# Spacing out the comparisons of the next tile, and moving TensorE's sums of their matches closer behind them, in a relational graph layer

## The diff under test

VectorE's eight comparisons for the next tile stand behind the one-hot matrices of chunks 48, 52, ... 76 of the tile in place of 76, 78, ... 90. TensorE's eight sums stand behind the aggregations of chunks 46, 50, ... 74 in place of 70, 72, ... 84. The count moves from chunk 94 to 82 and the weights from 96 to 86. The instructions themselves and their number are unchanged, and so is everything from `PE_ROWS` (108) on.

```diff
@@ -31,12 +31,13 @@
 LO_AHEAD = 4
 UP = 6
 CMAX = 12
-PE_CMP = 70
+CMP_STEP = 4
+PE_CMP = 46
 DVE_READ = 36
 DVE_SEG = 40
-DVE_CMP = 76
-DVE_SUM = 94
-DVE_W = 96
+DVE_CMP = 48
+DVE_SUM = 82
+DVE_W = 86
@@ -722,8 +723,8 @@
                 if t + 1 < NTL:
-                    if PE_CMP <= k < PE_CMP + 2 * NCMP and k % 2 == 0:
-                        sum_matches(t + 1, (k - PE_CMP) // 2)
+                    if PE_CMP <= k < PE_CMP + CMP_STEP * NCMP and (k - PE_CMP) % CMP_STEP == 0:
+                        sum_matches(t + 1, (k - PE_CMP) // CMP_STEP)
@@ -1106,8 +1107,8 @@
-                    if DVE_CMP <= k < DVE_CMP + 2 * NCMP and k % 2 == 0:
-                        compare(t + 1, (k - DVE_CMP) // 2)
+                    if DVE_CMP <= k < DVE_CMP + CMP_STEP * NCMP and (k - DVE_CMP) % CMP_STEP == 0:
+                        compare(t + 1, (k - DVE_CMP) // CMP_STEP)
```

More of the change, by code:

```diff
@@ L253, in gnn @@
         assert TC % GC == 0 and SB % 8 == 0 and DVE_CMP > PE_CMP
-        assert PE_CMP + 2 * NCMP <= DVE_SUM < PE_ROWS and DVE_ADD >= 2 * GC + 8 and DVE_ADD < PC
+        assert PE_CMP + CMP_STEP * NCMP <= DVE_SUM < PE_ROWS and DVE_SEG < DVE_CMP and DVE_ADD >= 2 * GC + 8 and DVE_ADD < PC
         rows_in = sem("rows_in")
```

## The program it belongs to

```python
def _L0_gnn_ref(x, edge_index, edge_type, W_rel, W_root, bias, W_res, b_res, gamma, beta):
    N, F_in = x.shape                                  # 6250 nodes, 128 features
    R = W_rel.shape[0]                                 # 65 relations
    src, dst = (edge_index[0], edge_index[1])          # 200000 edges, sorted by dst
    seg = dst * R + edge_type
    msrc = x[src]
    sums = jax.ops.segment_sum(msrc, seg, num_segments=N * R).reshape(N, R, F_in)
    cnt = jax.ops.segment_sum(jnp.ones_like(seg, dtype=x.dtype), seg, num_segments=N * R).reshape(N, R, 1)
    agg = sums / jnp.maximum(cnt, 1.0)
    conv = jnp.einsum('nri,rio->no', agg, W_rel) + x @ W_root + bias
    h = conv + x @ W_res + b_res
    # batch norm over the nodes with gamma and beta, then relu
    ...
x = _layernorm(x + _L0_gnn_ref(...), axis=-1)
```

## Where the time went without the edit

| | |
|---|---|
| median of 3 runs | 2265.22 us (2262.27 to 2266.84) |
| profiled execution, its own time | 2267.18 us |
| span in the profile | 2265.5 us |
| mean granted TensorE clock | 0.914 |
| TensorE matmul busy | 1996.5 us (88%) |
| TensorE weight load busy | 1859.0 us (82%) |
| VectorE busy | 1461.1 us (64%) |
| ScalarE busy | 876.7 us (39%) |
| GpSimd busy | 1485.1 us (66%) |

### One profiled run, no edit

How to read it: one execution, slowest core, us unless ns; L and a number is a source line. 1 busy time by engine, 2 the same in 40 slices (tenths; PEclk the granted TensorE clock), 3 DMA queues, 4 the chain that set the end, 5 groups by cost and what they waited for, 6 DMA issues and landing times.

```text
span 2265.5 us, 33732 instructions
## 1 busy us (share of the span) xinstructions
PE 1996.5 (88%) x11218; PEld 1859.0 (82%) x11218; DVE 1461.1 (64%) x2539; ACT 876.7 (39%) x1648; POOL 1485.1 (66%) x1583
## 2 busy tenths in 40 slices
PE   5879989979987998987997998997998898898897
PEld 3869969968987987986995996995998797897797
DVE  8756757656665666655665675765665676765556
ACT  4424424423433433432442442442442343443243
POOL 6756766765775775774775676776676577677450
PEclk9889989979987989987998999987999898998899
DMA  8734444443443453453443453453344344344333
GB/s 273 188 75 96 111 93 96 111 90 80 110 106 72 99 113 82 108 111 70 100 110 79 98 114 86 101 112 88 87 111 98 81 108 106 86 105 106 71 82 115
DMA packets 246495, 233.77 MB, mean 103 GB/s; under 512 B 27097, under 2 KB 241795, under 8 KB 245683
## 3 DMA queue, kind: packets, MB, share of 16 engines
q0 software_dynamic: 223392, 203.98, 40.5%
q1 hardware_dynamic: 22931, 27.60, 3.9%
HBM read 218.68 MB, written 12.80 MB: 102 GB/s over the span
## 4 chain that ended last, share of the span: by engine, by line
PE 79%; DVE 12%; DMA 4%; POOL 2%; issue 2%; ACT 0%; SPq 0%; DVEq 0%; ACTq 0%; POOLq 0%
PE tb L685 35%; PE ps L656 32%; DVE same L974 6%; PE tb L585 5%; PE ps L660 4%; DVE onehot L1035 4%; DMA xg<-xtab,srcT 3%; POOL xg L546 2%; POOL wsb L536 1%; DMA wsb<-in_x_dram,srcT 0%; DVE same L1226 0%; DVE tmph L1057 0%; ACT agg L786 0%; PE tb L634 0%; DVE H L1062 0%
## 5 line engine op out<-in xcount | busy, mean ns | idle before, releaser
L546 POOL DMA_INDIRECT xg<-xtab,srcT x1548 | 1457.6, 942 | 699.1 <-PE ps L660 404.6
L1035 DVE TENSOR_SCALAR onehot<-iota,segT,vT 128x456 fp32r<-128x456 f32 x1563 | 1122.0, 744 | 740.2 <-PE ps L660 723.3
L786 ACT ACTIVATE agg<-ps 128x390 f32 (+1 forms) x1563 | 833.4, 535 | 1328.0 <-PE ps L660 1247.0
L656 PE MATMUL ps<-onehot,xg 128*128 128x390 f32 (+1 forms) x3126 | 1219.6, 477 | 48.6 <-DMA xg<-xtab,srcT 31.4
L685 PE MATMUL tb<-agg,wsb 128*128 128x216 f32 (+1 forms) x4290 | 1002.2, 363 | 2.2 <-ACT agg L786 1.9
L685 PEld LDWEIGHTS tb<-agg,wsb 128*128 128x128 f32 x4290 | 729.2, 192 | 4.9 <-ACT agg L786 3.4
L656 PEld LDWEIGHTS ps<-onehot,xg 128*128 128x128 f32 x3126 | 640.2, 207 | 99.9 <-DMA xg<-xtab,srcT 49.3
L660 PEld LDWEIGHTS ps<-onehot,xg 128*128 128x128 f32 x2930 | 610.6, 208 | 6.9 <-issue 1.7
L660 PE MATMUL ps<-onehot,xg 128*128 128x66 f32 x2930 | 595.5, 203 | 0.0
L585 PE MATMUL tb<-same,identb 128*128 128x512 bf16 x416 | 134.1, 455 | 189.6 <-DVE same L974 189.6
L585 PEld LDWEIGHTS tb<-same,identb 128*128 128x128 bf16 x416 | 36.0, 107 | 256.8 <-DVE same L974 222.5
(11 more groups left out here) (128 smaller groups left out, 342.1 us busy)
## 6 DMA issues: line engine op xcount, KB each, us to landing
xg<-xtab,srcT POOLq DMA_INDIRECT x1548, 2.7
xtab<-agg SPq DMA_DIRECT2D x4, 1536.0 KB, 5.6
hinit<-H SPq DMA_DIRECT2D x1, 3125.0 KB, 10.7
agg<-in_x_dram SPq DMA_DIRECT2D x4, 768.0 KB, 7.6
out_dram<-agg SPq DMA_DIRECT2D x6, 448.0 KB, 3.0
dsth<-in_dst_dram SPq DMA_DIRECT2D x23, 64.0 KB
eth<-in_edge_type_dram SPq DMA_DIRECT2D x23, 64.0 KB
wsb<-in_L_gnn_W_rel_dram SPq DMA_DIRECT2D x1, 960.0 KB, 8.2
```

The costliest lines, as they stand in the source:

```text
L546: pool.indirect_dma_start(out=xg[c % RING][:], out_offset=None, in_=xtab.bitcast(F32R), in_offset=bass.IndirectOffsetOnAxis(ap=srcT[t % 2] ...
L656: return nc.tensor.matmul(bank[:, 0:w], rows, onehot[o][:, 0:w], start=(part == 0), stop=(part == 1 and not carried))
L786: nc.scalar.activation(agg_group(g)[:, :, bass.ds(off, n)], ps[c % NRB][:, 0:n * R].rearrange("f (n r) -> f r n", r=R), ACT.Copy).then_inc ...
L1035: nc.vector.tensor_scalar(onehot[o][:].rearrange("p (a b) -> p a b", a=3), iota3[:, :, 0:IW], segT[t % 2][:, k:k + 1], vT[t % 2][:, k:k + ...
```

## Expected

The prediction took GpSimd's gathers as the bound: 1920 us of gathers, 46 us ahead and 70 us behind give 2036 us, and 25 us for TensorE overrunning the ring gives 2062 us, range 2038 to 2110 us.

## Measured

New time over old: 0.9041, so faster.

The changed kernel takes 2047.43 us (median of 8 runs, 2045.02 to 2049.27), beside 2264.03 us for the kernel before on the same chip (2258.48 to 2270.89, 8 runs): a ratio of 0.9041, with a 95% interval of 0.9028 to 0.9055, that is 217 us less. The forecast was 2062 us in a range of 2038 to 2110 us.

What follows compares the result with a forecast made beforehand.

Steps and rivals of the forecast that it cites:

- How long one sum waited: At every sum TensorE stands still through a one-hot matrix (0.75 us) and a comparison (1.35 us).
- Waits that would go: TensorE's waits for comparisons: nearly all of the 189.6 us goes, with chunks 43 to 46 in between.
- VectorE must keep up: On VectorE, four one-hot matrices and a comparison take about 4.4 us against four gathers of 1.24 us each.
- What bounds it then: GpSimd's gathers set the pace after the change, one every 1.24 us (0.94 busy and 0.30 idle).
- the floor: Whole kernel: 1548 gathers at 1.24 us are 1920 us, with 46 us ahead and 70 us behind: 2036 us.
- What stays above the floor: In stretches with transform products where its clock falls, TensorE overruns the ring; 25 us left for this.
- TensorE's time to spare: Away from the comparisons TensorE is not far behind GpSimd: 118.15 of 122 us busy, clock 0.93.
- The way to a slower kernel: Comparisons near the aggregation hold back one-hot matrices, the clock falls more often: about 2290 us; chance of slower 0.02.

## Looking back

### Why the prediction was right

**The cause.** The kernel before lost its 217 us because TensorE's sums of matches stood six chunks ahead of VectorE's comparisons, exactly as far as VectorE may run ahead with seven one-hot buffers. The comparison after one-hot matrix 76 could only start once chunk 70 was aggregated, and the sum of that comparison was what TensorE came to next, behind at most the products of chunk 70. So the 96 sums in the loop waited for 184.5 us, 1.9 us each on average. With the distance alone cut from six to two chunks, and the comparisons left two chunks apart and where they were, the kernel took 2048.3 us, the same as the full change (2047.4 us). With the spacing and place of the change but the old distance it took 2241.4 us, and TensorE's waits for the comparisons were 202.0 us.

**How long one sum waited: not as the prediction said.** The prediction had TensorE stand still at every sum through a one-hot matrix (0.75 us) and a comparison (1.35 us), 2.1 us. The sum that it read this from had waited for 0.93 us only, because products stood in front of it:

```profile
309.23 1.33 PE L685 MATMUL tb<-agg,wsb 128*128 128x216 f32 x6
309.43 0.75 DVE L1035 TENSOR_SCALAR onehot<-iota,segT,vT 128x456 fp32r<-128x456 f32 x1 [0.56 <-PE ps L660]
311.50 1.04 PE L585 MATMUL tb<-same,identb 128*128 128x512 bf16 x4 [0.93 <-DVE same L974]
```

In the whole trace 56 of the 96 sums stood behind such products and waited for 0.84 to 1.70 us, 1.3 us on average; the other 40 stood right behind an aggregation and waited for 2.1 to 5.0 us, 2.8 us on average. The forecast did not suffer, as it went by the total of 189.6 us.

**Waits that would go: right.** The prediction said that nearly all of the 189.6 us of waits would vanish, as two chunks of distance leave TensorE chunks 43 to 46 to work on while VectorE makes a one-hot matrix and a comparison. 29.2 us were left. Of these, 5.5 us belong to the first tile, which is prepared ahead of the loop and which the change does not touch (5.1 us before). The other 23.7 us are 13 waits, all right behind an aggregation, where TensorE goes through chunks without products faster than VectorE does. Four of them are 0.5 us long. The longest are 3.0 us, where VectorE also had to add results of the pass before into `H` between its one-hot matrices:

```profile
449.69 0.29 DVE L1058 SCALAR_TENSOR_TENSOR tmph<-iota,lastg,tb 128x72 f32<-128x72 f32 x1
450.11 0.23 DVE L1063 SCALAR_TENSOR_TENSOR H<-tmph,H 128x72 f32 x1
450.26 1.40 DVE L1036 TENSOR_SCALAR onehot<-iota,segT,vT 128x456 fp32r<-128x456 f32 x2
451.57 1.75 DVE L975 SCALAR_TENSOR_TENSOR same<-ps,rel 128x1536 bf16<-128x1536 f32 x1
453.38 1.89 PE L586 MATMUL tb<-same,identb 128*128 128x512 bf16 x4 [2.95 <-DVE same L975]
```

At distances of 6, 5, 4 and 2 chunks the waits were 189.6, 87.5, 41.1 and 22.4 us. At distances 5 and 4 one and two chunks of TensorE's work stand against some 2.2 us of VectorE's, which is how both waits had been forecast before they were run, as 70 to 110 us and 20 to 50 us. The Trainium skill says in "TensorE: Matmul & The Clock Gate", section "Step-by-step: what each phase is for", that only weight loads are pulled ahead and that "The MATMULs themselves stay in program order". The trace agrees: with the six-chunk distance, no matmul of the next chunk ran in any of the 96 waits before the four matmuls of the waiting sum, though its one-hot matrix had been made (VectorE was by then six chunks on).

**That VectorE must keep up: right, but reckoned against the wrong engine.** The prediction counted four one-hot matrices and a comparison, 4.4 us, against four gathers, 4.96 us, and took the spacing for a part of why it works. With the comparisons two chunks apart the same count is 2.85 us against 2.48 us, so VectorE would fall behind, and yet the kernel was as fast. The trace of that kernel shows why in a stretch with products: from sum to sum TensorE takes 3.3 to 3.9 us for two chunks, more than VectorE's 3 us or so, and it is VectorE that waits, here for 0.92 us until the sum has freed its half of `same`:

```profile
303.24 1.03 PE L585 MATMUL tb<-same,identb 128*128 128x512 bf16 x4
304.30 1.69 DVE L974 SCALAR_TENSOR_TENSOR same<-ps,rel 128x1472 bf16<-128x1472 f32 x1 [0.92 <-PE tb L585]
307.08 1.03 PE L585 MATMUL tb<-same,identb 128*128 128x512 bf16 x4
```

In chunks without products a deficit of 0.4 us a step would last at most eight steps, about 3 us, which is less than the 4.5 us of one-hot matrices (6 x 0.75) that VectorE is ahead; that this is why it costs nothing there was reckoned, not tested.

**What bounds it then: right.** The prediction said that GpSimd would set the pace with a gather per 1.24 us (0.94 us busy and 0.30 us to the next), for a floor of 2036 us. In the changed kernel the 1548 gathers leave from 45.5 to 1976.9 us, 1.248 us apart. Leaving out half of TensorE's products inside the loop gave 2036.9 us, only 10.5 us less, while TensorE's waits for gathers grew to 149.7 us. So the pace is GpSimd's. The Trainium skill says in "DMA: Bandwidth & Descriptors", section "SWDGE vs HWDGE vs iDMA", that for DMAs issued from GpSimd, indirect ones too, a GpSimd core runs code that computes the descriptors. The trace agrees as far as it can: the median gather keeps GpSimd busy for 937 or 938 ns in every one of these kernels, also in the one with a quarter of the gathers left out.

**That the floor came out within 1 us is in part luck.** Its terms were 46 us ahead of the gathers, 1920 us of gathers and 70 us behind. In the profile of the kernel with half of the products these are 45.3, 1929.4 and 62.2 us: one term was 9 us too small, the other 8 us too large.

**What stays above the floor: sized too large.** The prediction left 25 us for stretches in which TensorE overruns the ring at half clock, and did not work them out from anything. The changed kernel took 11 us more than the floor (2047.4 - 2036). In its profile the gathers span 1931.4 us, only 2 us more than with half of the products left out, and 68.1 us follow them. So nearly nothing was lost to overruns: even in a window at a clock of 0.83 GpSimd issued 25 gathers in 30 us. The mean clock was also higher than before, 0.951 in place of 0.914. TensorE's time to spare had been read well: 118 of 122 us busy leaves 3.2%, and with one gather in four left out the kernel took 1981 us, 67 us or 3.3% less than the changed kernel.

**Why more was gained than was waited.** Before and after differ by 220.5 us of span, 160.4 us of waits for comparisons and 71.2 us of TensorE's busy time (with 11.2 us more of waits for gathers against it): 160.4 + 71.2 - 11.2 = 220.4. The same instructions ran 71 us shorter, at a higher granted clock: in one window of before with five of these waits (11.2 us in 30 us) the clock was 0.56, that is mostly the 1.2 GHz level. In another window with comparisons, with TensorE busy for 22.96 of 30 us, it was 1.00, so not every such stretch lost clock. Over the whole kernel 149 us less of waiting went together with 71 us less of busy time. The prediction reached the right sum from the other end, from the gathers, and needed no price for the clock.

**The way to a slower kernel did not come.** The rival had the comparisons, now close to the aggregation, hold back one-hot matrices and give 2290 us. Its sum does not come out as it was told: 96 comparisons at twice 1.35 us are 259 us, which on top of the kernel before with its old waits would be some 2520 us; 2290 us is near the floor of 2036 us with 259 us added. In the trace after, TensorE's list of waits names none for a one-hot matrix. Some may be hidden in the 17.6 us (18 waits) whose end the profile gives no cause for: one of 1.85 us, at 154.58 us, ended just after a one-hot matrix that came late. The kernel before had 15.4 us (20 waits) of that kind, so nothing was added to speak of. VectorE itself waited 515.6 us for TensorE in front of one-hot matrices.

### What to carry to other kernels

When engine A runs ahead of engine B by a ring of n buffers, side work that A hands to B must be consumed later in B's order than the point where A is released to produce it, by at least A's time for it. Here n was 7. Measured against the kernel with n - 5 chunks between (2048 us), a consumer placed n - 1 chunks ahead cost some 215 us, n - 2 chunks 84 us, and n - 3 chunks 15 us. Move the distance first: spacing such work out brought 1.1% at the old distance and nothing that could be measured at the new one. And take the floor from the engine that issues steadily between the stalls, at its interval times its count: its gathers took 1931 us here for a forecast of 1920 us, while the 160 us by which the waits fell are 57 us short of the gain.

### What the runs showed of the hardware that was not expected

The granted clock fell where TensorE had to wait often, and not only in the kernel before. With half of the products left out, TensorE waited for gathers 280 times in 149.7 us, and the mean granted clock fell to 0.848; these windows of that kernel show it:

```profile
1620.00:1630.00 10.00, 7.53 (x40) 5.88 (x39) 6.09 (x9) 4.55 (x9) 7.56 (x9) 0.95 0.48 107
1630.00:1640.00 10.00, 8.80 (x31) 7.74 (x31) 6.43 (x14) 3.66 (x8) 7.56 (x9) 0.50 0.49 107
1640.00:1650.00 10.00, 9.78 (x35) 8.94 (x34) 6.59 (x10) 4.69 (x10) 7.56 (x9) 0.50 0.47 106
```

After a stretch in which TensorE was busy for 7.53 of 10 us, the clock stood at 0.50 (1.2 GHz) in the next two windows. In the second of them TensorE looked almost full (9.78 of 10 us), and yet GpSimd went on with 9 gathers in each window. So a high busy share of TensorE is no sign that it is the bound: beside it one reads the clock, and the engine whose interval does not change. That kernel, with half of the products and the lowest clock of all, was still 10.5 us faster than the changed kernel.

The clock did not follow the sum of the waits. With the sums six chunks ahead and the comparisons two chunks apart, TensorE waited 189.6 us for them at a mean clock of 0.914. With the same distance and the comparisons four chunks apart it waited longer, 202.0 us, at 0.932, and was busy for 33 us less with the same instructions. That waits close together cost more clock than waits spread out would fit this pair, but nothing else was run on it.
